# Squares in place of a Gram product, GpSimd for the shifted residual, and the second column half first, in the last stage of a four-layer kernel

## The chip, the core and the metric

The kernel runs on one NeuronCore of a Trainium2 chip. Its engines are TensorE (PE), VectorE (DVE), ScalarE (ACT), GpSimd (POOL) and SyncE (SP, which here only issues transfers). The metric is the device time of one launch in microseconds; less is better.

## The reference

The input x is one image of 256 channels by 32 x 32 positions. Four layers follow each other: a grouped convolution block with a mask (L0), a whitened low-rank gain (L1), an attention layer with batch norm and residual (L2), and the last one, which the change touches:

```python
def _L3_conv_ref(x, Wt, Wp, Wg, Wz, gn_w, gn_b):
    t, p, g = Wt x, Wp x, Wg x              # 128 x 1024 each
    y = _rbf_kernel(t, p, g)                # y = c0 + c1 t + c2 t^2, c from sums over g, g p, g p^2
    z = Wz y                                # 256 x 1024
    mu = mean(z)                            # over all of z
    var = mean((z - mu) ** 2)
    zn = (z - mu) * rsqrt(var + EPS)
    return zn * gn_w + gn_b + x             # gn_w, gn_b per channel
```

So the last stage needs two numbers over all of z before it can put anything out: the sum and the sum of squares.

## The kernel before

Channels lie on the 128 partitions in two tiles (m = 0, 1), positions along the free dimension, 1024 columns. `hs(h)` is a half of 512 columns, `qs(c)` a quarter of 256. Everything is written out by hand: each engine has its own instruction list, and semaphores (`wait_ge`, `then_inc`) alone order them. PSUM is `ps` with eight banks of 512 float32 columns.

The last stage, which is all that the change touches, goes like this. DVE makes y3 in four quarters (L878), each with its row sum in `y_sum`; half of the linear parts `lin` come from ACT (L571). z = Wz y has a bank for each tile m and half h (banks 0 to 3; `z3_at`), written in eight pieces of a quarter each (L1244, `Z3_PIECES`). The sum of z comes from the row sums of y3 and the column sum of Wz (ACT, L595, into `gn_st` column 0). The sum of squares is not taken from z: with the Gram matrix `gram` = Wz^T Wz, it is the sum over columns of y (gram y). PE makes U = gram y for each of the four quarters (L1251), DVE multiplies it by y3 and sums (`yu_piece`, L886, four pieces, into `yu_sum`), and L901 reduces the four into `gn_st` column 1. PE adds both over the partitions with a matrix of ones (L1257, the "sum product"; the product with `gn_eps`, L1254, goes ahead of it in the same accumulation). Then come the small steps: DVE `gn_nm` (minus the mean, L904), `gn_sums` (L905), `gn_ve` (L907, both inputs are columns of `gn_sums`), POOL raises it to the power -1/2 (`gn_rs`, L434), DVE `gn_s` (L913).

Meanwhile ACT makes `xg` = x3 + gb, the residual with both shifts, in two instructions of 128x1024 (L590), and, as soon as the mean is known, takes the mean from banks of z in place (L601, `zc_done`). The output is then z * gn_s + xg: six quarters on DVE straight from PSUM (L919, `OUT_DVE`); two quarters are scaled by ACT into `zn` (L606) and added to xg by POOL (L439), and ACT centres the two quarters beside them (L608). SP stores four quarters one by one and then two halves (`STORES`, L336). The first column half is put out first.

The order on each engine around this: on PE, U0, U1, one z3 piece (`Z3_EARLY`), U2, U3, the gn_eps product, two z3 pieces, the sum product, the five other z3 pieces. On DVE, y3 pieces 0 to 3, four yu pieces, the reduction, the small steps, the output. On ACT, lin pieces, xg of m = 0, `y_scaled`, xg of m = 1, the centring. On POOL nothing between `gb` (L431) and the power.

Of the kernel before, what the change touches and what calls it, by code (L numbers as in the profile page):

```python
# [10 lines left out]
P = 128  # L11
# [37 lines left out]
def build(nc, x, pack_a, pack_b, w2t, wz2t, w3t, wz3t, out):  # L49
# [6 lines left out]
    with ctx:  # L56
# [122 lines left out]
        yu_sum = sb("yu_sum", [P, 4])  # L179
# [102 lines left out]
        gns_done, gb_done, gnb_done, xg_ready = sem("gns_done"), sem("gb_done"), sem("gnb_done"), sem("xg_ready")  # L282
        zc_done, zn_done, o_dve, o_pool, out_done = (sem(s) for s in ("zc_done", "zn_done", "o_dve", "o_pool", "out_done"))
# [4 lines left out]
        Z3_PIECES = [(m, qs(2 * h + c)) for h in range(2) for m in range(KT) for c in range(2)]  # L288

        def z3_at(m, c):  # L290
# [4 lines left out]
        OUT_PIECES = [(0, qs(0), "dve"), (0, qs(1), "dve"), (1, qs(0), "dve"), (1, qs(1), "dve"),  # L295
                      (0, qs(2), "dve"), (0, qs(3), "pool"), (1, qs(3), "pool"), (1, qs(2), "dve")]
        STORES = [(0, qs(0)), (0, qs(1)), (1, qs(0)), (1, qs(1)), (0, hs(1)), (1, hs(1))]
        OUT_DVE, OUT_POOL = ([(m, c) for m, c, adder in OUT_PIECES if adder == a] for a in ("dve", "pool"))
        Z3_EARLY, Z3_BEFORE_SUMS = 1, 3
# [41 lines left out]
        def _(pool):  # L341
# [89 lines left out]
            nc.gpsimd.tensor_tensor(gb[:, :], gnb, bn_b[:, :], ALU.add).then_inc(gb_done, 1)  # L431

# [10 lines left out]
        def _(act):  # L443
# [144 lines left out]
            act.wait_ge(gb_done, 1)  # L588
            for m in range(KT):
                nc.scalar.activation(xg[:, m, :], x3[:, m, :], ACT.Identity, bias=gb[:, m:m + 1]).then_inc(xg_ready, 1)  # L590
                if m == 0:

                    act.wait_ge(wz3sum_ready, 1)
                    act.wait_ge(y3_ready, len(Y3_PIECES))
                    nc.scalar.activation(y_scaled[:, :], y_sum[:, :], ACT.Identity, scale=wz3_sum[:, 0:1],  # L595
                                         accum_out=gn_st[:, 0:1]).then_inc(gnst_done, 1)

            act.wait_ge(gnsum_done, 1)
            for m in range(KT):
                act.wait_ge(z3_done, 1 + Z3_PIECES.index((m, qs(1))))  # L600
                nc.scalar.activation(bank(Z3 + m), bank(Z3 + m), ACT.Identity, bias=gn_nm[:, 0:1]).then_inc(zc_done, 1)  # L601
            act.wait_ge(gns_done, 1)
            act.wait_ge(gnb_done, 1)
            for m in range(KT):
                act.wait_ge(z3_done, 1 + Z3_PIECES.index((m, qs(3))))
                nc.scalar.activation(zn[:, m, qs(3)], z3_at(m, qs(3)), ACT.Identity, scale=gn_s[:, m:m + 1],  # L606
                                     bias=gn_b[:, m:m + 1]).then_inc(zn_done, 1)
                nc.scalar.activation(z3_at(m, qs(2)), z3_at(m, qs(2)), ACT.Identity, bias=gn_nm[:, 0:1]).then_inc(zc_done, 1)  # L608
# [3 lines left out]
        def _(dve):  # L612
# [269 lines left out]
            def yu_piece(n):  # L882
                c = Y3_PIECES[n]
                dve.wait_ge(u_done, n + 1)
                dve.wait_ge(y3_ready, n + 1)
                nc.vector.scalar_tensor_tensor(out=gp[:, c], in0=ps[:, U[n], 0:c.stop - c.start], scalar=1.0, in1=y3[:, c],  # L886
                                               op0=ALU.mult, op1=ALU.mult, accum_out=yu_sum[:, n:n + 1]).then_inc(yu_done, 1)
# [10 lines left out]
            yu_piece(3)  # L898

            dve.wait_ge(yu_done, 4)  # L900
# [15 lines left out]
            for n, (m, c) in enumerate(OUT_DVE):  # L916
                if n > 0:
                    dve.wait_ge(zc_done, 1 + m + KT * (c.start // HALF))
# [7 lines left out]
        def _(pe):  # L926
# [314 lines left out]
            def z3_pieces(first, last):  # L1241
                for m, c in Z3_PIECES[first:last]:
                    pe.wait_ge(y3_ready, 1 + Y3_PIECES.index(c))
                    mm(z3_at(m, c), wz3_sb[:, ms(m)], y3[:, c], start=True, stop=True, skip_group_check=True).then_inc(z3_done, 1)  # L1244


            for n, c in enumerate(Y3_PIECES):
                if n == 2:
# [59 lines left out]
```

## Time and profile before

| | us |
|---|---|
| median of three runs | 93.32 (92.88 to 93.4) |
| the profiled execution's own time | 92.96 |
| its span | 90.9 |
| PE busy | 81.5 (90%) |
| DVE busy | 67.0 (74%) |
| ACT busy | 51.5 (57%) |
| POOL busy | 32.2 (35%) |

The span goes from the first to the last record of the trace; the profiled time has 2.06 us around it. A timeline row gives start and length in us, the engine, the line of the kernel, the operation, output<-input by the program's names, shapes, and how many instructions it merges (x2); in brackets stands the idle time before it and what ended it. PE is the matmul, PEld its weight load. A float32 product is two loads and two passes. Names are those of the memory, so y3 is shown as `y`, xg as `x_sb`, x3 as `v`, o_sb and gp as `z`, and t3q as `rb`.

### The profile page before, as it was taken

To read this page: it belongs to the slowest core of one execution; us is meant where nothing else is said; L and a number is where in the kernel's file an instruction comes from. 1 tells how busy PE (TensorE), PEld (TensorE's weight loads), DVE (VectorE), ACT (ScalarE), POOL (GpSimd) and SP (SyncE) were. 2 spreads that over 40 slices of the span, in tenths; PEclk is the share of its full clock that TensorE was granted. 3 is DMA by queue.
4 is the path that set the end of the run, shared out by engine and by line. 5 is a ranking of instruction groups with operands and counts; after the bars stand their busy time and mean duration, and the time that the engine had idled before them with its cause. 6 is when DMAs were issued, how large, how long until landed. Compare 5 with 4: busy or idle time off the path is not lost.

```text
span 90.9 us, 1337 instructions
## 1 busy us (share of the span) xinstructions
PE 81.5 (90%) x448; PEld 62.5 (69%) x450; DVE 67.0 (74%) x156; ACT 51.5 (57%) x96; POOL 32.2 (35%) x48
## 2 busy tenths in 40 slices
PE   3979999999986998999999999999998999999500
PEld 1323877683745886889898999999956888478300
DVE  5669965995587882999295759876699979695840
ACT  4153252991066839997794949810028537796630
POOL 6911373895304403911969552200040000001250
PEclk9999999999999999999999999999999999999997
DMA  1898000000000000000000000000000000000183
GB/s 20 337 398 310 0 0 0 0 0 0 0 4 0 7 0 0 0 0 0 7 4 0 0 0 0 0 0 7 0 0 0 0 0 0 0 0 0 48 288 130
DMA packets 2278, 3.54 MB, mean 39 GB/s; under 512 B 224, under 2 KB 1760, under 8 KB 2272
## 3 DMA queue, kind: packets, MB, share of 16 engines
q1 hardware_dynamic: 2128, 3.31, 10.1%
q10 hardware_dynamic: 144, 0.16, 0.6%
q8 instruction: 3, 0.05, 0.2%
q14 instruction: 3, 0.02, 0.1%
HBM read 2.42 MB, written 1.05 MB: 38 GB/s over the span
## 4 chain that ended last, share of the span: by engine, by line
PE 63%; DVE 10%; issue 6%; POOL 6%; ACT 5%; DMA 5%; ACTq 0%; DVEq 0%; POOLq 0%
PE ps L1126 13%; PE ps L1205 10%; PE ps L1108 8%; PE ps L1093 7%; PE ps L951 5%; DMA pa<-in_pack_a 5%; PE ps L1085 4%; POOL z_l L396 3%; PE ps L1251 2%; PE ps L940 2%; DVE bn_st L796 2%; PE ps L1012 2%; PE ps L931 2%; PE ps L1244 2%; DVE nmx L747 1%
## 5 line engine op out<-in xcount | busy, mean ns | idle before, releaser
L747 DVE TENSOR_REDUCE nmx<-ps 128x1 f32<-128x1024 f32 x8 | 9.8, 1222 | 5.6 <-PE ps L1093 5.6
L522 ACT CAST et_h<-ps 128x512 fp32r<-128x512 f32 x16 | 8.6, 589 | 3.5 <-PE ps L1108 2.9
L628 DVE TENSOR_TENSOR et_l<-ps,et_h 128x512 fp32r<-128x512 f32 x16 | 10.2, 681 | 0.4 <-ACT et_h L522 0.4
L516 ACT ACTIVATE ex<-ps,nmx 128x1024 f32<-128x1024 f32 x8 | 9.1, 1132 | 1.7 <-DVE nmx L747 1.7
L931 PE MATMUL ps<-warm 128*128 128x512 bf16 x22 | 7.1, 464 | 1.5 <-POOL warm L342 1.4
L1108 PE MATMUL ps<-ident,ex 128*128 128x128 f32 x64 | 8.4, 274 | 0.0
L1108 PEld LDWEIGHTS ps<-ident,ex 128*128 128x128 f32 x64 | 7.3, 140 | 1.0 <-issue 0.2
L422 POOL TENSOR_TENSOR v<-x_sb,z 128x512 f32<-128x512 f32 x4 | 5.2, 1303 | 5.1 <-ACT x_sb L528 5.0
L1085 PE MATMUL ps<-p_h,t_h 128*128 128x512 f32 x16 | 6.6, 414 | 0.3 <-ACT ex L516 0.3
L1093 PE MATMUL ps<-p_l,t_h 128*128 128x512 f32 x16 | 6.3, 395 | 0.0
L1093 PE MATMUL ps<-p_h,t_l 128*128 128x512 f32 x16 | 6.3, 393 | 0.0
L931 PEld LDWEIGHTS ps<-warm 128*128 128x128 bf16 x24 | 2.7, 118 | 4.5 <-issue 2.2
L414 POOL TENSOR_SCALAR ex<-ex,rinv 128x1024 f32<-128x1024 f32 x4 | 4.5, 1127 | 3.5 <-DVE rinv L767 3.5
L434 POOL TENSOR_TENSOR gn_rs<-gn_ve,mhalf 128x1 f32<-128x1 f32 x1 | 0.5, 547 | 14.5 <-DVE gn_ve L907 14.5
L1126 PE MATMUL ps<-et_l,g_h 128*128 128x256 f32 x32 | 5.1, 287 | 0.0
L993 PE MATMUL ps<-z_h,w_h 128*128 128x512 f32 x12 | 5.1, 422 | 0.0
L994 PE MATMUL ps<-z_h,w_l 128*128 128x512 f32 x12 | 4.7, 392 | 0.0
L1205 PE MATMUL ps<-z_h,w_h 128*128 128x256 f32 (+1 forms) x16 | 4.2, 346 | 0.4 <-ACT z_h L568 0.4
L1126 PE MATMUL ps<-et_h,g_h 128*128 128x256 f32 x32 | 4.6, 284 | 0.0
L428 POOL TENSOR_TENSOR bn_rs<-bn_ve,mhalf 128x1 f32<-128x1 f32 x2 | 1.1, 552 | 9.7 <-DVE bn_ve L809 9.7
L1126 PEld LDWEIGHTS ps<-et_l,g_h 128*128 128x128 f32 x32 | 4.4, 189 | 0.1
L1126 PE MATMUL ps<-et_h,g_l 128*128 128x256 f32 x32 | 4.5, 282 | 0.0
(202 smaller groups left out, 208.0 us busy)
## 6 DMA issues: line engine op xcount, KB each, us to landing
x_sb<-in_x SPq DMA_DIRECT2D x2, 512.0 KB, 4.6
out<-z SPq DMA_DIRECT2D x4, 128.0 KB, 2.0
out<-z SPq DMA_DIRECT2D x2, 256.0 KB, 2.5
w2t_sb<-in_w2t SPq DMA_DIRECT2D x1, 384.0 KB, 5.6
w3t_sb<-in_w3t SPq DMA_DIRECT2D x1, 384.0 KB, 5.9
pb<-in_pack_b SPq DMA_DIRECT2D x1, 164.0 KB, 5.0
pa<-in_pack_a ACTq DMA_DIRECT2D x1, 152.0 KB, 4.3
wz_sb<-in_wz2t SPq DMA_DIRECT2D x1, 128.0 KB, 5.5
```

Of the source, the lines that this page charges most:

```text
L422: nc.gpsimd.tensor_tensor(v[:, m, hs(h)], v0[:, m, hs(h)], z[:, m, hs(h)], ALU.add).then_inc(v_ready, 1)
L516: nc.scalar.activation(ex[:, i % 2, :], pair(SCORE[i]), ACT.Exp, bias=nmx[:, i:i + 1], accum_out=rsum[:, i:i + 1]).then_inc(ex_done, 1)
L522: nc.scalar.copy(et_h[:, b * HT:(b + 1) * HT, ms(i)], bank(TRANS + b).rearrange("p (j n) -> p j n", j=HT)).then_inc(eth_ready, 1)
L628: return nc.vector.tensor_tensor(dst, src, as32(high), ALU.subtract)
L747: nc.vector.tensor_reduce(nmx[:, i:i + 1], pair(SCORE[i]), axis=AX.X, op=ALU.max, negate=True).then_inc(mx_done, 1)
L931: mm(bank(b), warm[:, 0:P], warm[:, :], start=True, stop=True)
L993: mm(bank(b[h]), w2_h[:, k, cols], z_h[:, k, hs(h)], start=(k == 0), stop=False)
L1085: mm(b, t2_h[:, ms(i)], p2_h[:, hs(h)], start=True, stop=False)
L1093: j = mm(b, tpart[:, ms(i)], ppart[:, hs(h)], start=False, stop=(n == 1))
L1108: k = nc.tensor.transpose(ps[:, TRANS + b, ms(j)], ex[:, i % 2, ms(b * HT + j)], ident[:, :])
L1126: i = mm(ps[:, WSUM[q], qs(q % 2)], gpart[:, j, :], epart[:, j, qs(q)], start=(s == 0), stop=(s == W_PRODUCTS - 1), skip_group_check=True)
L1205: i = mm(ps[:, L3_BANKS[h][q], c.start - h * HALF:c.stop - h * HALF], w[:, k, (GCOL, PCOL, TCOL)[q]], xp[:, k, c], start=(n == 0 and k == ...
```

## The change

It does four things in the last stage.

- The U product of column quarter 1 and its DVE piece are dropped (`U_PIECES`); in their place ACT squares the two z3 pieces of that quarter (m = 0, 1) out of PSUM and sums them (`zsq_done`, into columns 3 and 4 of `yu_sum`, now five wide). DVE's reduction waits for both.
- The z3 pieces of quarter 1 are made first and both early (`Z3_EARLY` 2, `Z3_BEFORE_SUMS` 4), then those of half 1, and those of quarter 0 last, behind ACT's reads of their banks.
- xg goes from ACT to POOL, as a tensor_scalar (add gb, multiply by 1.0) of 128x1024 for each m, behind `gb` and the fourth y3 piece and ahead of the power in POOL's list.
- The halves are exchanged in the output: half 1 (quarters 2 and 3) is put out first, half 0 last.

```diff
...
         gram = sb("gram", [P, PR])
         wz3_sum = sb("wz3_sum", [P, 1])
         y_sum = sb("y_sum", [P, 4])
-        yu_sum = sb("yu_sum", [P, 4])
+        yu_sum = sb("yu_sum", [P, 5])
         y_scaled = sb("y_scaled", [P, 4])
         gn_st = sb("gn_st", [P, 2])
         gn_eps = sb("gn_eps", [P, 2])
...
         z3_done, gram_done, gram_read, wz3sum_ready, u_done, yu_done, gnst_done, gnavg_done, gnsum_done, gnve_done, gnrs_done = (
             sem(s) for s in ("z3_done", "gram_done", "gram_read", "wz3sum_ready", "u_done", "yu_done", "gnst_done", "gnavg_done", "gnsum_done", "gnve_done", "gnrs_done"))
         gns_done, gb_done, gnb_done, xg_ready = sem("gns_done"), sem("gb_done"), sem("gnb_done"), sem("xg_ready")
+        zsq_done = sem("zsq_done")
         zc_done, zn_done, o_dve, o_pool, out_done = (sem(s) for s in ("zc_done", "zn_done", "o_dve", "o_pool", "out_done"))
         Z_ORDER, ZA_ORDER, STATS_ORDER = (0, 2, 1, 3), (2, 1, 3), (0, 2, 3, 1)
         ACT_Z, POOL_Z = (0, 3), (2, 1)
         Y3_PIECES = [qs(c) for c in range(4)]
-        Z3_PIECES = [(m, qs(2 * h + c)) for h in range(2) for m in range(KT) for c in range(2)]
+        Z3_SQUARED = [(m, qs(1)) for m in range(KT)]
+        Z3_PIECES = Z3_SQUARED + [(m, qs(2 + c)) for m in range(KT) for c in range(2)] + [(m, qs(0)) for m in range(KT)]
+        U_PIECES = (0, 2, 3)
         def z3_at(m, c):
             h = c.start // HALF
             return ps[:, Z3 + 2 * h + m, c.start - h * HALF:c.stop - h * HALF]
-        OUT_PIECES = [(0, qs(0), "dve"), (0, qs(1), "dve"), (1, qs(0), "dve"), (1, qs(1), "dve"),
-                      (0, qs(2), "dve"), (0, qs(3), "pool"), (1, qs(3), "pool"), (1, qs(2), "dve")]
-        STORES = [(0, qs(0)), (0, qs(1)), (1, qs(0)), (1, qs(1)), (0, hs(1)), (1, hs(1))]
+        OUT_PIECES = [(0, qs(2), "dve"), (0, qs(3), "dve"), (1, qs(2), "dve"), (1, qs(3), "dve"),
+                      (0, qs(0), "dve"), (0, qs(1), "pool"), (1, qs(1), "pool"), (1, qs(0), "dve")]
+        STORES = [(0, qs(2)), (0, qs(3)), (1, qs(2)), (1, qs(3)), (0, hs(0)), (1, hs(0))]
         OUT_DVE, OUT_POOL = ([(m, c) for m, c, adder in OUT_PIECES if adder == a] for a in ("dve", "pool"))
-        Z3_EARLY, Z3_BEFORE_SUMS = 1, 3
+        Z3_EARLY, Z3_BEFORE_SUMS = 2, 4
         W_PRODUCTS = 3 * NT
         CONV2_ROWS = (slice(0, ROWS // 2), slice(ROWS // 2, ROWS))
...
             pool.wait_ge(bnb_done, KT)
             nc.gpsimd.tensor_tensor(gb[:, :], gnb, bn_b[:, :], ALU.add).then_inc(gb_done, 1)
+            pool.wait_ge(gb_done, 1)
+            pool.wait_ge(x3_ready, len(X3_PIECES))
+            pool.wait_ge(y3_ready, len(Y3_PIECES))
+            for m in range(KT):
+                nc.gpsimd.tensor_scalar(xg[:, m, :], x3[:, m, :], gb[:, m:m + 1], 1.0, ALU.add, ALU.mult).then_inc(xg_ready, 1)
+
             pool.wait_ge(gnve_done, 1)
             nc.gpsimd.tensor_tensor(gn_rs[:, :], gn_ve[:, :], mhalf[:, 0:1], ALU.pow).then_inc(gnrs_done, 1)
...
                 nc.scalar.activation(t3q[:, hs(h)], bank(tb), ACT.Square).then_inc(t3q_ready, 1)
             lin_piece(3)
-            act.wait_ge(gb_done, 1)
-            for m in range(KT):
-                nc.scalar.activation(xg[:, m, :], x3[:, m, :], ACT.Identity, bias=gb[:, m:m + 1]).then_inc(xg_ready, 1)
-                if m == 0:
-
-                    act.wait_ge(wz3sum_ready, 1)
-                    act.wait_ge(y3_ready, len(Y3_PIECES))
-                    nc.scalar.activation(y_scaled[:, :], y_sum[:, :], ACT.Identity, scale=wz3_sum[:, 0:1],
-                                         accum_out=gn_st[:, 0:1]).then_inc(gnst_done, 1)
+            for n, (m, c) in enumerate(Z3_SQUARED):
+                act.wait_ge(z3_done, n + 1)
+                nc.scalar.activation(gpp[:, qs(n)], z3_at(m, c), ACT.Square, accum_out=yu_sum[:, 3 + n:4 + n]).then_inc(zsq_done, 1)
+            act.wait_ge(wz3sum_ready, 1)
+            act.wait_ge(y3_ready, len(Y3_PIECES))
+            nc.scalar.activation(y_scaled[:, :], y_sum[:, :], ACT.Identity, scale=wz3_sum[:, 0:1],
+                                 accum_out=gn_st[:, 0:1]).then_inc(gnst_done, 1)
             act.wait_ge(gnsum_done, 1)
             for m in range(KT):
-                act.wait_ge(z3_done, 1 + Z3_PIECES.index((m, qs(1))))
-                nc.scalar.activation(bank(Z3 + m), bank(Z3 + m), ACT.Identity, bias=gn_nm[:, 0:1]).then_inc(zc_done, 1)
+                act.wait_ge(z3_done, 1 + Z3_PIECES.index((m, qs(3))))
+                nc.scalar.activation(bank(Z3 + KT + m), bank(Z3 + KT + m), ACT.Identity, bias=gn_nm[:, 0:1]).then_inc(zc_done, 1)
             act.wait_ge(gns_done, 1)
             act.wait_ge(gnb_done, 1)
             for m in range(KT):
-                act.wait_ge(z3_done, 1 + Z3_PIECES.index((m, qs(3))))
-                nc.scalar.activation(zn[:, m, qs(3)], z3_at(m, qs(3)), ACT.Identity, scale=gn_s[:, m:m + 1],
+                act.wait_ge(z3_done, 1 + Z3_PIECES.index((m, qs(0))))
+                nc.scalar.activation(zn[:, m, qs(1)], z3_at(m, qs(1)), ACT.Identity, scale=gn_s[:, m:m + 1],
                                      bias=gn_b[:, m:m + 1]).then_inc(zn_done, 1)
-                nc.scalar.activation(z3_at(m, qs(2)), z3_at(m, qs(2)), ACT.Identity, bias=gn_nm[:, 0:1]).then_inc(zc_done, 1)
+                nc.scalar.activation(z3_at(m, qs(0)), z3_at(m, qs(0)), ACT.Identity, bias=gn_nm[:, 0:1]).then_inc(zc_done, 1)
         @block.vector
...
                                                op0=ALU.mult, op1=ALU.add, accum_out=y_sum[:, n:n + 1]).then_inc(y3_ready, 1)
-            def yu_piece(n):
+            def yu_piece(i):
+                n = U_PIECES[i]
                 c = Y3_PIECES[n]
-                dve.wait_ge(u_done, n + 1)
+                dve.wait_ge(u_done, i + 1)
                 dve.wait_ge(y3_ready, n + 1)
                 nc.vector.scalar_tensor_tensor(out=gp[:, c], in0=ps[:, U[n], 0:c.stop - c.start], scalar=1.0, in1=y3[:, c],
-                                               op0=ALU.mult, op1=ALU.mult, accum_out=yu_sum[:, n:n + 1]).then_inc(yu_done, 1)
+                                               op0=ALU.mult, op1=ALU.mult, accum_out=yu_sum[:, i:i + 1]).then_inc(yu_done, 1)
             lin_piece(0)
             y3_piece(0)
...
             yu_piece(0)
             yu_piece(1)
             yu_piece(2)
-            yu_piece(3)
-
-            dve.wait_ge(yu_done, 4)
+
+            dve.wait_ge(yu_done, 3)
+            dve.wait_ge(zsq_done, len(Z3_SQUARED))
             nc.vector.reduce_sum(gn_st[:, 1:2], yu_sum[:, :], axis=AX.X).then_inc(gnst_done, 1)
             dve.wait_ge(gnavg_done, 1)
...
             dve.wait_ge(gns_done, 1)
             for n, (m, c) in enumerate(OUT_DVE):
                 if n > 0:
-                    dve.wait_ge(zc_done, 1 + m + KT * (c.start // HALF))
+                    dve.wait_ge(zc_done, 1 + m + KT * (1 - c.start // HALF))
                 nc.vector.scalar_tensor_tensor(out=o_sb[:, m, c], in0=z3_at(m, c), scalar=gn_s[:, m:m + 1], in1=xg[:, m, c],
                                                op0=ALU.mult, op1=ALU.add).then_inc(o_dve, 1)
                 if n == 0:
...
             def z3_pieces(first, last):
                 for m, c in Z3_PIECES[first:last]:
                     pe.wait_ge(y3_ready, 1 + Y3_PIECES.index(c))
+                    if c == qs(0):
+                        pe.wait_ge(zsq_done, m + 1)
                     mm(z3_at(m, c), wz3_sb[:, ms(m)], y3[:, c], start=True, stop=True, skip_group_check=True).then_inc(z3_done, 1)
-            for n, c in enumerate(Y3_PIECES):
-                if n == 2:
+            for i, n in enumerate(U_PIECES):
+                c = Y3_PIECES[n]
+                if i == 1:
                     z3_pieces(0, Z3_EARLY)
                 pe.wait_ge(y3_ready, n + 1)
                 mm(ps[:, U[n], 0:c.stop - c.start], gram[:, :], y3[:, c], start=True, stop=True).then_inc(u_done, 1)
```

## Rows read from the trace of the kernel before

**Rows 1.** The page: span, and share of each engine in the chain.
```profile
span 90.9 us, 1337 instructions
...
PE 63%; DVE 10%; issue 6%; POOL 6%; ACT 5%; DMA 5%; ACTq 0%; DVEq 0%; POOLq 0%
```

**Rows 2.** The chain of waits, 74 to 91 us: start, length, piece.
```profile
79.36 1.13 PE ps L1251 x4
...
82.96 0.16 PE ps L1257 x2
...
87.11 0.48 DVE z L919
```

**Rows 3.** Timeline of PE and PEld in short windows, 80.3 to 83.5 us.
```profile
80.33 0.59 PE L1244 MATMUL ps<-y,wz_sb 128*128 128x256 f32 x2
...
81.06 0.81 PE L1251 MATMUL ps<-y,gram 128*128 128x256 f32 x3
...
82.15 0.81 PE L1244 MATMUL ps<-y,wz_sb 128*128 128x256 f32 x3
...
82.58 0.38 PE L1244 MATMUL ps<-y,wz_sb 128*128 128x256 f32 x1
...
82.72 0.30 PEld L1257 LDWEIGHTS ps<-gn_st,ones_w 128*128 128x128 f32 x2 [0.16 <-DVE gn_st L901]
...
82.79 0.31 PE L1257 MATMUL ps<-gn_st,ones_w 128*128 128x2 f32 x2
...
82.93 0.19 PEld L1244 LDWEIGHTS ps<-y,wz_sb 128*128 128x128 f32 x1
...
82.96 0.89 PE L1244 MATMUL ps<-y,wz_sb 128*128 128x256 f32 x3
```

**Rows 4.** Timeline of DVE, 81.0 to 87 us.
```profile
81.01 0.08 DVE L878 DVE_READ_ACCUMULATOR y<-rb,cf,ex 128x1 f32 x1
81.01 0.42 DVE L886 SCALAR_TENSOR_TENSOR z<-ps,y 128x256 f32<-128x256 f32 x1
...
82.04 0.42 DVE L886 SCALAR_TENSOR_TENSOR z<-ps,y 128x256 f32<-128x256 f32 x1
...
82.50 0.16 DVE L901 TENSOR_REDUCE gn_st<-yu_sum 128x1 f32<-128x4 f32 x1
...
83.40 0.22 DVE L907 SCALAR_TENSOR_TENSOR gn_ve<-gn_sums,gn_nm 128x1 f32<-128x1 f32 x1
...
85.17 1.65 DVE L919 SCALAR_TENSOR_TENSOR z<-ps,gn_s,x_sb 128x256 f32<-128x256 f32 x4
```

**Rows 5.** ACT: timeline, and L590 by tile (ns: min/median/max, first and last start).
```profile
76.77 0.60 ACT L585 ACTIVATE rb<-ps 128x512 f32<-128x512 f32 x1
...
L590 ACT ACTIVATE x_sb<-v,gb x2: 1132/1134/1136, 80.0 to 81.5; 128x1024 f32<-128x1024 f32 x2
...
81.39 0.19 ACT L595 ACTIVATION_READ_ACCUMULATOR y_scaled<-y_sum,wz_sum 128x1 f32 x1
...
83.33 1.24 ACT L601 ACTIVATE ps<-ps,gn_nm 128x512 f32<-128x512 f32 x2 [0.72 <-DVE gn_nm L904]
...
85.82 0.44 ACT L608 ACTIVATE ps<-ps,gn_nm 128x256 f32<-128x256 f32 x1
```

**Rows 6.** POOL: two lines (ns: min/median/max, first and last start), and timeline.
```profile
L414 POOL TENSOR_SCALAR ex<-ex,rinv x4: 1122/1126/1133, 46.4 to 56.1; 128x1024 f32<-128x1024 f32 x4
...
L390 POOL TENSOR_SCALAR z<-x_sb x2: 1492/1496/1499, 16.2 to 17.7; 128x512 f32<-128x512 f32 x2
...
83.70 0.55 POOL L434 TENSOR_TENSOR gn_rs<-gn_ve,mhalf 128x1 f32<-128x1 f32 x1 [14.46 <-DVE gn_ve L907]
```

**Rows 7.** Timelines of POOL and DVE, 20 to 22 us and 46 us.
```profile
20.37 1.30 POOL L396 TENSOR_TENSOR z_l<-z,z_h 128x512 fp32r<-128x512 f32 x1
...
20.48 1.20 DVE L710 SCALAR_TENSOR_TENSOR z_mv<-z_mv 128x1 f32<-128x1 f32 x1
...
46.23 1.27 DVE L628 TENSOR_TENSOR et_l<-ps,et_h 128x512 fp32r<-128x512 f32 x2
```

## Prediction

> **What bounds the kernel now.** I read the page first [rows 1]. PE is 63% of the chain that ended last. That is an average over 90.9 us; the change lies in the last 12 us, so I read the chain of waits there next [rows 2]. The reader is to see three stretches. From 79.36 to 83.12 the chain runs through PE with no idle piece: U products, z3 products, the eps product, two z3 products, the sum product (L1257). Then comes a string of tiny steps, DVE gn_nm, gn_sums, gn_ve, then POOL's power, then DVE gn_s. The third is the output: DVE, ACT's zn and centring, DVE's last piece at 87.11, and the stores, which end with the span.
>
> Who really releases the sum product decides the case, and two views seem to disagree. The timeline of PEld says that its weight load was idle for 0.16 us until DVE's gn_st and began at 82.72 [rows 3]; DVE's own timeline shows four L886 pieces back to back, the first at 81.01 and the last at 82.04, and then the reduction, ending 82.50 + 0.16 = 82.66 [rows 4]. Read alone, that makes DVE the bound, and one piece less (starts 1.03 / 3 = 0.34 us apart) a gain of some 0.35 us. But the passes of the matmuls say otherwise [rows 3]. Each z3 product is two passes, and of the three passes ahead of the sum product the first starts at 82.15 and the last at 82.58, one every 0.21 us; the next slot is 82.79, exactly when L1257 starts. Its load was done early enough that it cost nothing: for the next product the load stands at 82.93 and the pass at 82.96, 0.03 us apart, while here it is 0.07 us. So PE's own queue and DVE's gn_st arrive within some 0.04 us of each other.
>
> **The change part by part.**
>
> 1. U product of quarter 1 and its DVE piece removed, z3 for (1, q1) brought forward. On PE, up to the sum product: before, U0, U1, one z3, U2, U3, eps, two z3. After, U0, two z3, U2, U3, eps, two z3. All but eps have 256 columns, each has two passes, and the count ahead of the sum product is eight both times; the times that set their pace are unchanged too: U2 needs the third y3 piece as before, and U3 follows it at PE's own pace: the three passes from 81.06 (U2's second, U3's two) take 0.81 us, as the three from 82.15 do [rows 3], so they start at 81.06, 81.27 and 81.49. So the sum product still cannot start before 82.79. Saved on PE: 0.
>
> On DVE one piece goes, but not all of its 0.35 us comes back. U2's second pass starts at 81.06 and one pass takes 0.38 us (82.58), so U2 is done at 81.44, and U3 at 81.06 + 0.81 = 81.87 [rows 3]. The quarter-2 piece can thus start about 81.47, the quarter-3 piece about 81.91 rather than 82.04; the reduction, 0.46 us behind the start of the last piece before, goes from 82.50 to 82.37 and ends at 82.53. So DVE gains 0.13 us, and PE's slot at 82.79 hides all of it. Bounds: 0 if PE's slots are what they seem, 0.04 us if the load's lateness had cost something, 0.35 us if PE were no bound at all. I take 0, since the slots are seen one by one.
>
> 2. ACT squares two z3 quarters. No row has a Square of 128x256 out of PSUM. From below it is the centring of a quarter, 0.44 us; from above the Square of 128x512, 0.60 us; and the read of the accumulator is 0.19 us beside it [rows 5]. The second z3 quarter ends at 80.33 + 0.59 = 80.92 [rows 3], where U1 and one z3 ended before. ACT is free then: its xg started at 80.0 [rows 5]. First square from 80.54 (the first z3 product takes U1's place and ends about 0.43 us ahead of the second), second from about 81.0, done with its read by 81.0 + 0.60 + 0.19 = 81.8 at most. Then y_scaled, some 0.4 us with its own read of 0.19 [rows 5], by 82.2. DVE wants both by 82.37, PE by 82.72. Both are hidden, with 0.2 us and more to spare; if that cover were gone, each microsecond late would cost one. The new wait of DVE on the squares stands in front of the reduction, with the sum's readers gn_nm, gn_sums and gn_ve queued behind it. PE's new waits on the squares stand behind the sum product and are met 1 us before.
>
> 3. xg leaves ACT. Its two instructions of 1.13 us end at 82.6, and ACT has nothing to do until 83.33 [rows 5]. Saved: 0. It is only what makes room for the squares.
>
> 4. xg goes to POOL, ahead of the power in its queue. This is the one part on or near the path. The start is set by the wait on the fourth y3 piece, done at 81.09 [rows 4]; POOL starts 0.08 us behind a release (gn_ve 83.62, power 83.70 [rows 4, 6]), so 81.17. What does POOL take for 128x1024, one input, add a per-partition scalar and multiply by 1.0? The trace has no add-multiply. Nearest is the multiply-add with a per-partition scalar, the same shape and types, four times between 1.122 and 1.133 us. Far from them is the maximum with one operation, 1.496 us for only 512 columns, which would be 2.99 us for 1024 [rows 6]. I take 1.13: two arithmetic operations, same operands. Two of them end at 81.17 + 2 x 1.13 = 83.43.
>
> The Trainium skill (GPSIMD Engine Reference, section on side-by-side cycle accounting) says that a body of at most two ALU operations an element runs at about 1.03 cycles an element, at a clock of 1.2 GHz; an estimate from it is 0.88 us for 1024 elements and some dispatch, so by it any two arithmetic operations cost what the multiply-add does, and the sum stays as it is.
>
> Who is behind xg? First the power, due at 83.70: 0.2 us of slack. Second, less plainly, DVE's gn_ve (due 83.40, 0.22 us), through the memory port. The trace has the case [rows 7]: at 20.48 a one-column scalar_tensor_tensor on DVE with both inputs in SBUF (L710) took 1.20 us instead of the 0.22 of gn_ve, and ended at 21.68, while POOL's two-input L396 ran from 20.37 to 21.67. So such a DVE instruction ends about 0.01 us after POOL's. gn_ve is of that kind (gn_sums twice), gn_nm, gn_sums and the L886 pieces are not, as they read PSUM and at most one SBUF input. DVE's et_l pieces, PSUM and SBUF, took 1.27 us for two beside the first of those POOL multiply-adds, at 46.4 [rows 6, 7], 0.64 each as elsewhere, so the remaining pieces keep their times. gn_ve then ends at the later of 83.62 (its own time) and 83.44: 83.62. Cost 0, with 0.18 us left; past that, each microsecond of xg costs one, since the power follows gn_ve. DVE's gn_s, which waits for xg too, follows the power and has more room.
>
> The Trainium skill (SBUF — State Buffer, Who interferes with whom) speaks against this change: a DVE instruction with two SBUF inputs and a GpSimd instruction that reads SBUF lock each other out of one port for their whole length. By that rule, the trace agrees (1.20 against 0.22 us), gn_ve is the instruction that it would hold.
>
> 5. Halves exchanged. Same eight products, six DVE pieces, two POOL pieces, six stores of the same sizes. The one difference: ACT's second centring (L601) now reads a bank completed by the second product behind the sum product, with passes at about 83.47 and 83.69 (three passes from 82.96 end at 83.85, 0.38 behind the start of the third), so it ends about 84.07; before, it began at 83.33 + 1.24 - 0.65 = 83.92 [rows 3, 5]. It ends some 0.15 us later, at 84.7; DVE wants it for its third output piece, the second of the four from 85.17, at about 85.58 [rows 4]. Cost 0. After the sum product four products are left, not five, so PE ends 0.4 us earlier, off the path. From gn_s on, the tail is the same.
>
> **Sum.** 0 (PE) + 0 (ACT) + 0 (xg) + 0 (order) = 0 against the profiled run's 92.96 us (its span 90.9, and 2.06 around it). The median of the three runs shown is 93.32, 0.36 above it, so I predict 93.3.
>
> **The rivals.**
>
> A, faster: DVE, not PE, released the sum product, as the idle note of its weight load says. Then the 0.13 us that the pieces really save, at most 0.35, goes to the end: 93.19 to 92.97. For it speaks the note at 82.72; against it the pass slots. Even in full it is 0.38%, under the 0.5% that a measurement of this kernel can tell from no change. And it needs xg to be off POOL by 83.27, which the 83.43 above already forbids: gn_ve would end at 83.44 and leave 0.18 us at most.
>
> B, slower: the add-multiply on POOL does not run at the multiply-add's pace. It decides from 1.22 us an instruction (83.61 - 81.17, halved; gn_ve ends 0.01 behind xg). At the maximum's pace, 2.99 us, xg ends at 87.15; gn_ve or the power waits for it, and the power starts at about 87.2 in place of 83.70: + 3.5, 96.8. In between, 1.5 us each gives 84.17 and + 0.6, 93.9. For it: the one POOL tensor_scalar that is no multiply-add takes 2.6 times as long an element. Against it: that one is a maximum and has a single operation.
>
> C, slower by a little: gn_sums (a copy out of PSUM, 83.21) is held by the port as gn_ve would be. Then it ends at 83.44, gn_ve starts at about 83.5 and ends at 83.7: + 0.1, not to be measured. No row shows such a copy beside POOL.
>
> **How the numbers follow.** No change, with C in it: 0.66. A: 0.10. B at the full price: 0.17. Something between (1.25 to 1.6 us an instruction, or squares late): 0.07. The range for 8 in 10 takes in all but the full B: 92.8 (A with the 0.2 us that the runs scatter) to 94.0 (1.5 us each). Faster by over 0.5%: 0.06, from A together with scatter. Slower by over 0.5%: 0.17 + 0.06 = 0.23. Within: 0.71.
>
> **What would show it.** Right: the sum product at about 82.79 behind a weight load that is now ahead of it; gn_st's reduction ends near 82.53; two POOL rows for xg of 1.13 us, from 81.17 to 83.4; gn_ve stretched a little beyond 0.22 or not at all; the power at 83.70; the last DVE output piece at 87.11. Wrong: a sum product at 82.6 or before (A), xg rows of 1.25 us and more with the power right behind them (B), a Square on ACT that ends after 82.4, or a longer gap between gn_st and the load.

## The result and the profile after

The changed kernel takes 92.28 us (median of 10 runs) against 93.33 for the kernel before (10 runs), a ratio of 0.9919 with a 95% interval of 0.9892 to 0.9946 (the quotient of the two medians is 0.989). Measured again with the last runs it was 0.9909 (0.9875 to 0.9942). So it is some 0.8% faster, where no change was forecast. The profiled execution took 92.31 us with a span of 90.6, so 1.71 us lie around the span; before, it was 92.96 and 90.9, so 2.06.

First the page of the changed kernel: its span and the busy time and count of each engine.

```profile
span 90.6 us, 1340 instructions
PE 81.0 (89%) x448; PEld 62.1 (69%) x448; DVE 66.9 (74%) x154; ACT 50.4 (56%) x98; POOL 34.5 (38%) x50
```

Before, DVE had 156 busy instructions and POOL 48. These two counts will matter more than the busy times. Next the timelines of PE, PEld and DVE in the changed kernel, around the sum product (now L1268; [rows 3, 4] before).

```profile
82.47 0.38 PE L1254 MATMUL ps<-y,wz_sb 128*128 128x256 f32 x1
82.69 0.28 PE L1268 MATMUL ps<-gn_st,ones_w 128*128 128x2 f32 x2
...
82.48 0.40 PEld L1268 LDWEIGHTS ps<-gn_st,ones_w 128*128 128x128 f32 x2
...
80.90 0.08 DVE L885 DVE_READ_ACCUMULATOR y<-rb,cf,ex 128x1 f32 x1
...
81.80 0.42 DVE L894 SCALAR_TENSOR_TENSOR z<-ps,y 128x256 f32<-128x256 f32 x1
...
82.27 0.16 DVE L909 TENSOR_REDUCE gn_st<-yu_sum 128x1 f32<-128x5 f32 x1
...
83.27 0.22 DVE L915 SCALAR_TENSOR_TENSOR gn_ve<-gn_sums,gn_nm 128x1 f32<-128x1 f32 x1
...
84.25 0.23 DVE L921 TENSOR_SCALAR gn_s<-pb,gn_rs 128x2 f32<-128x2 f32 x1 [0.77 <-POOL gn_rs L443]
```

The last y3 piece stood between 80.75 and 81.53 us in the profiles of all runs below, moved by what happens ahead of the last stage. So I count from the start of its accumulator read (80.90 here, 81.01 before). The sum product follows it by 1.79 us, by 1.78 before: the weight load is now early (82.48), and the product still waits for PE's slot, 0.22 us behind the pass at 82.47. The reduction follows by 1.37 us instead of 1.49. gn_s follows by 3.35 instead of 3.37. The chain up to the output has gained 0.02 us.

Then the new work, by tile (ns: min/median/max, first and last start), and POOL's output pieces in its timeline.

```profile
L599 ACT ACTIVATE z<-ps x2: 385/385/385, 80.4 to 80.9; 128x256 f32<-128x256 f32 x2
L599 ACT ACTIVATION_READ_ACCUMULATOR z<-ps x2: 196/196/196, 80.7 to 81.1; 128x1 f32 x2
...
L440 POOL TENSOR_SCALAR x_sb<-v,gb x2: 1122/1124/1125, 81.2 to 82.3; 128x1024 f32<-128x1024 f32 x2
...
83.57 0.55 POOL L443 TENSOR_TENSOR gn_rs<-gn_ve,mhalf 128x1 f32<-128x1 f32 x1 [0.16 <-DVE gn_ve L915]
86.28 1.41 POOL L448 TENSOR_TENSOR z<-z,x_sb 128x256 f32<-128x256 f32 x2 [2.17 <-ACT z L613]
```

The squares take 0.39 us each, xg 1.12 us each on POOL, gn_ve is not held. One thing is off: POOL's first output piece starts 2.03 us behind gn_s. Before it was 86.06 - 84.38 = 1.68. DVE's last output piece kept its place, 2.73 us behind gn_s in both.

So the gain is not in the change's own chain. It lies largely in the two stretches that I had taken as fixed: the tail from gn_s to the end of the span, 90.6 - 84.25 = 6.3 us instead of 6.5, and the time around the span. The last store shows what the tail is made of. Its issue on SP's queue and its time to landing, first before, then in the changed kernel:

```profile
87.66 0.33 SPq L336 DMA_DIRECT2D out<-z  x1
...
out<-z SPq DMA_DIRECT2D x1, 256.0 KB, 2.8
```

```profile
87.89 0.38 SPq L339 DMA_DIRECT2D out<-z  x1
...
out<-z SPq DMA_DIRECT2D x1, 256.0 KB, 2.3
```

It is issued 3.28 us behind gn_s before and 3.64 in the changed kernel: there it stands behind POOL's late output pieces, the last of which ends at 87.69 us, and behind the store ahead of it, whose issue lasts until 87.79. But it lands 2.8 us after its issue before and 2.3 in the changed kernel. So the changed kernel loses some 0.35 us ahead of the last store and gains some 0.5 us in it. The DMA view from 88 us to the end shows the tail. First the kernel before, then the changed one: GB/s in 40 equal slices, then the queues.

```profile
GB/s 246 355 437 382 410 410 328 355 410 301 492 382 410 382 300 328 410 300 219 55 27 27 27 27 27 27 27 0 0 0 0 0 0 0 0 0 0 0 0 0
...
q14 instruction: 1, 0.01, 1.5%
```

```profile
GB/s 14 14 0 123 246 369 423 382 382 410 437 410 328 301 383 382 410 410 437 437 328 301 137 28 0 0 0 0 0 0 0 0 0 0 0 0 0 0 0 0
...
q1 hardware_dynamic: 296, 0.53, 47.1%
```

Before, the last seven slices at work, of 0.075 us each, run at 27 GB/s, which is one packet of 2 KB in each slice, where the slices of full work run at 300 to 490. So packets go one at a time for 0.5 us ("lone packets" from here on), as if one of the 16 DMA engines worked alone after the others were done. And an instruction fetch (q14, 8 KB) lies among the last stores, at 88.8 us; its share of 1.5% of 16 engines over 3 us is 0.7 us. In the changed kernel no fetch is in this stretch (it is at 86.9) and no engine is left alone.

### The profile page after: what moved, and what is told of

Read it like the earlier page. It is cut to its first block, busy times and chain, and to the rows that moved or that the text cites. A ratio compares the mean times of both kernels' runs of the same rounds, so it can differ in the third digit from the quotient of the medians.

```text
span 90.6 us, 1340 instructions
## 1 busy us (share of the span) xinstructions
PE 81.0 (89%) x448; PEld 62.1 (69%) x448; DVE 66.9 (74%) x154; ACT 50.4 (56%) x98; POOL 34.5 (38%) x50
## 4 chain that ended last, share of the span: by engine, by line
PE 64%; DVE 9%; issue 7%; POOL 6%; DMA 5%; ACT 4%; POOLq 1%; DVEq 0%; ACTq 0%
PE ps L1134 13%; PE ps L1213 10%; PE ps L1116 8%; PE ps L1101 7%; PE ps L959 5%; DMA pa<-in_pack_a 5%; PE ps L1093 4%; POOL z_l L399 3%; PE ps L948 2%; PE ps L1254 2%; DVE bn_st L803 2%; PE ps L1020 2%; PE ps L1262 2%; PE ps L939 2%; DVE nmx L754 1%
## 5 line engine op out<-in xcount | busy, mean ns | idle before, releaser
L440 POOL TENSOR_SCALAR x_sb<-v,gb 128x1024 f32<-128x1024 f32 x2 | 2.2, 1124 | 12.1 <-DVE y L885 12.1
```

## The experiments

"Distance" is a run's reported time less its span, as the mean of its executions; "tail" is from gn_s to the end of the span; "lag" is from gn_s to POOL's first output piece. The expectations count all records of an engine, waits included: DVE 183 and POOL 70 before, 181 and 73 after. One of the waits ahead of xg is a record of its own, which is why POOL has three more and not two.

| kernel | DVE, POOL records | ratio (95%) | distance | tail | lag | fetch |
|---|---|---|---|---|---|---|
| before (two profiles) | 183, 70 | 1 | 2.09 | 6.51, 6.43 | 1.68 | 88.8 |
| changed (two profiles) | 181, 73 | 0.9919, 0.9909 | 1.75 | 6.31, 6.29 | 2.03 | 86.9 |
| swap_only | 183, 70 | 1.0055 (1.0032 to 1.0078) | 2.09 | 6.97 | 1.68 | 89.1 |
| pool_only | 183, 73 | 1.0003 (0.9978 to 1.0028) | 2.09 | 6.26 | 2.01 | 87.4 |
| no_swap | 181, 73 | 0.9936 (0.9912 to 0.9961) | 1.72 | 6.28 | 2.03 | 87.7 |
| before_pool3 | 183, 73 | 0.9961 (0.9930 to 0.9993) | 2.09 | 6.26 | 2.01 | 87.3 |
| before_act2_sem | 183, 70 | 0.9986 (0.9954 to 1.0018) | 2.09 | 6.61 | 1.68 | 88.9 |
| after_dve2 | 183, 73 | 0.9964 (0.9933 to 0.9995) | 2.13 | 6.15 | 2.01 | 87.0 |
| after_pe2 | 181, 73 | 0.9968 (0.9930 to 1.0006) | 1.75 | 6.21 | 2.03 | 87.9 |
| before_dve_less2 | 181, 70 | 1.0005 (0.9972 to 1.0038) | 1.72 | 6.53 | 1.67 | 88.9 |
| before_pool3_dve_less2 | 181, 73 | 0.9966 (0.9940 to 0.9992) | 1.73 | 6.30 | 2.01 | 87.4 |
| swap_pool3 | 183, 73 | 0.9997 (0.9968 to 1.0027) | 2.10 | 6.23 | 2.02 | 87.1 |
| before_dve16 | 199, 70 | 0.9977 (0.9945 to 1.0009) | 1.73 | 6.60 | 1.67 | 85.3, 88.9 |
| after_pool10 | 181, 83 | 0.9930 (0.9902 to 0.9959) | 1.74 | 5.88 | 1.67 | 52.2 |
| after_z3_pool10 | 181, 83 | 0.9878 (0.9840 to 0.9917) | 1.76 | 5.88 | 1.68 | 52.4 |
| after_pool1 | 181, 74 | 0.9884 (0.9840 to 0.9928) | 1.76 | 5.87 | 1.67 | 82.6 |

Spans scatter by 1 us and more between executions of one kernel, so a ratio of a few tenths of a percent says little by itself. Distance is the sharp measure: the executions of kernels with 183 DVE records lie at 2.02 to 2.17 (72, and 118 more of the kernel before that ran beside them, at 2.02 to 2.16), those with 181 or 199 at 1.68 to 1.81 (89), and none between. The tail is read from one profile for each run; profiles with the same POOL count differ by 0.1 to 0.2 us, swap_only apart.

### One part alone, one part undone

The kernel before, unchanged:

> The unchanged kernel, run against itself. In the first profile the last store ended with one DMA engine alone: 0.7 us of packets behind all others, after an instruction fetch of 8 KB at 88.8 us that took 0.71 us among the stores. Theory F (the fetch collides with the last stores): the fetch is again near 88.8, the lone packets are again there, span 90.8 to 91.1, and span to reported time 2.0 us as before. Rival R (the first profile was one of a wide scatter): fetch and lone packets differ from profile to profile, and the distance from span to time is 1.75 as in the changed kernel. Time ratio 1.000 by both.

The ratio was 1.0014 (0.9989 to 1.0038). Fetch, lone packets and distance came back: they belong to the kernel, not to the one profile.

The exchange of halves alone:

```diff
-        Z3_PIECES = [(m, qs(2 * h + c)) for h in range(2) for m in range(KT) for c in range(2)]
+        Z3_PIECES = [(0, qs(1))] + [(m, qs(2 + c)) for m in range(KT) for c in range(2)] + [(1, qs(1))] + [(m, qs(0)) for m in range(KT)]
...
-        OUT_PIECES = [(0, qs(0), "dve"), (0, qs(1), "dve"), (1, qs(0), "dve"), (1, qs(1), "dve"),
...
+        OUT_PIECES = [(0, qs(2), "dve"), (0, qs(3), "dve"), (1, qs(2), "dve"), (1, qs(3), "dve"),
...
```

> The kernel before with the column halves exchanged and nothing else: four U products, xg on ACT. Theory S (putting the second half out first is what gains, through the stores): ratio 0.992, the stores end earlier by 0.3 us against the last DVE piece. Theory F (instruction fetch): no instruction was added or taken on POOL, so the fetch stays at 88.8 and the ratio is 1.000. Theory P (the sum product comes earlier by pieces saved): 1.000.

Slower by 0.55%, which no theory had; the fetch took longer here, and the lone packets came later. Of its DMA view from 88 to 92 us, GB/s in slices of 0.1 us, the queue's line and the time to landing of the last store:

```profile
GB/s 338 267 103 287 430 369 348 389 430 369 369 410 348 369 389 389 226 41 0 0 0 0 20 20 20 20 41 20 20 0 0 0 0 0 0 0 0 0 0 0
...
q14 instruction: 1, 0.01, 1.8%
...
out<-z SPq DMA_DIRECT2D x1, 256.0 KB, 3.3
```

1.8% of 16 engines over 4 us is 1.15 us (1.18 in the trace), and the store took 3.3 us to land, where the last one before took 2.8. Between the other stores' packets and the lone ones only the fetch is under way: it runs from 89.11 to 90.29 us, the others' packets end at 89.81, and eight packets of 2 KB follow from 90.29 to 90.93, one behind the other. So the packets that came last seem to have waited for the end of the fetch. Theory S is out.

xg on POOL alone, ACT keeping `y_scaled`:

```diff
+            for m in range(KT):
+                nc.gpsimd.tensor_scalar(xg[:, m, :], x3[:, m, :], gb[:, m:m + 1], 1.0, ALU.add, ALU.mult).then_inc(xg_ready, 1)
...
-                nc.scalar.activation(xg[:, m, :], x3[:, m, :], ACT.Identity, bias=gb[:, m:m + 1]).then_inc(xg_ready, 1)
```

> The kernel before with xg on POOL and nothing else: four U products, no squares, first half out first. POOL gets two instructions and some waits more, ACT two fewer. Theory F (a POOL instruction count moves an instruction fetch away from the last stores): the fetch is at about 87.0, no lone packets at the end, ratio 0.992. Theory S (order of halves): 1.000. By the prediction's sum: xg ends 2.2 us behind the fourth y3 piece, the power is not held, ratio 1.000.

Tail 6.26, so 0.2 us shorter, with a fetch at 87.4 and a lag of 2.01; the timed ratio, 1.0003 (0.9978 to 1.0028), did not show it.

The changed kernel with outputs, stores and centring in the old order of halves:

```diff
-        Z3_PIECES = Z3_SQUARED + [(m, qs(2 + c)) for m in range(KT) for c in range(2)] + [(m, qs(0)) for m in range(KT)]
+        Z3_PIECES = Z3_SQUARED + [(m, qs(0)) for m in range(KT)] + [(m, qs(2 + c)) for m in range(KT) for c in range(2)]
...
```

> The changed kernel with the halves in the old order: squares on ACT, three U products, xg on POOL, the first half out first (its four z3 quarters ahead of the sum product). Theory F: fetch at 87.0 and ratio 0.992 as the changed kernel. Theory S: the gain is gone, 1.000. Theory P (pieces saved, sum product 0.03 us earlier against y3): 0.9995 to 1.000.

The ratio was 0.9936: the gain stays without the exchange, and the distance stays short. What this kernel has that pool_only has not is the squares part, and with it two DVE records fewer.

### Counts instead of work

Three idle instructions on POOL:

```diff
+            for i in range(3):
+                nc.gpsimd.memset(spare[:, i:i + 1], 0.0)
             pool.wait_ge(gnve_done, 1)
```

> The kernel before with three one-column memsets more on POOL, in its idle time behind gb; xg stays on ACT. In the runs so far the last instruction fetch stood at 88.7 to 89.1 where POOL had 70 instructions, and at 86.9 to 87.7 where it had 73, and there POOL's first output piece began 0.45 us behind its wait's end instead of 0.11. Theory N (the number of POOL instructions alone does both): fetch near 87.3, lag 0.45, no lone packets at the end, distance from span to time 2.09. Rival X (the work of xg on POOL does it): fetch 88.7, lag 0.11. Ratio by N 0.997 to 1.002, as xg on POOL alone gave 1.000.

Three idle memsets do all that xg on POOL did: fetch 87.3, lag 2.01, tail 6.26. Some lone packets stayed (27 GB/s for 0.4 us). Theory N holds, X is out.

Two idle instructions on ACT, and a semaphore:

```diff
+            for i in range(2):
+                nc.scalar.copy(spare[:, i:i + 1], warm[:, 0:1])
...
+        unused = sem("unused")
```

> The kernel before with two one-column copies more on ACT at the start and one semaphore more, unused. The distance from span to time was 2.09 in all kernels with four U products and 1.74 in both with three. If it hangs on ACT's instruction count (123 against 121) or on the number of semaphores: 1.74 and ratio 0.9965. If on DVE's or PE's list: 2.09 and ratio 1.000.

Distance 2.09: neither ACT's count nor the number of semaphores.

The changed kernel with two idle instructions on DVE, at its start:

```diff
+            for i in range(2):
+                nc.vector.memset(spare[:, i:i + 1], 0.0)
```

> The changed kernel with two one-column memsets more on DVE at the start, so that DVE has as many instructions as before (183 for 181). If the distance from span to time hangs on DVE's count: 2.09, and ratio 0.9955 in place of 0.992. Otherwise 1.74 and 0.992 to 0.9935.

Distance 2.13: two DVE instructions more take back all that the changed kernel had gained outside the trace, and the ratio goes back from 0.9919 to 0.9964 (0.9933 to 0.9995). The other candidate is PE's count:

```diff
-WARM_START, WARM_CONV1, WARM_GRAM, WARM_BN, WARM_Z3 = 9, 1, 3, 5, 6
+WARM_START, WARM_CONV1, WARM_GRAM, WARM_BN, WARM_Z3 = 10, 1, 3, 5, 6
```

> The changed kernel with one warm product more at the start (its load and one pass: PE has 945 records as before, 943 in the changed kernel). If the distance from span to time hangs on PE's count: 2.09, and ratio 0.9955. Otherwise 1.74 and 0.992 to 0.9935.

Distance 1.75: not PE. (Its ratio, 0.9968, missed the 0.992 to 0.9935 expected, with spans of 91.15 us in the median: in its profile the last y3 piece came at 81.53, late by what lies ahead of the last stage.)

Two DVE instructions fewer in the kernel before, by merged zero fills:

```diff
-            for c in c1_h + c1_l:
-                nc.vector.tensor_copy(c, zeros.rearrange("p (r c) -> p r c", c=PADC)).then_inc(pad_zero, 1)
+            for t in (et_h, et_l):
+                nc.vector.tensor_copy(t[:, 0:2, 0:ROWS * PADC], zeros.unsqueeze(1).broadcast_to([P, 2, ROWS * PADC])).then_inc(pad_zero, 1)
```

> The kernel before with two DVE instructions fewer: the four zero fills of the padded convolution inputs at the start become two of twice the size; nothing else is touched. Theory D (the time outside the trace hangs on the number of DVE instructions, 181 or 183): distance from span to time 1.75 in place of 2.09, ratio 0.9965. If the squares or the dropped U product themselves do it: 2.09 and 1.000.

The distance fell to 1.72 as expected, but the time did not (1.0005): the spans of these executions were longer (median 91.25 us for 90.8). In the profiled one, a short one, the last y3 piece came at 80.84 us for 80.79 in before_again, and the tail is 6.53 for 6.43, which makes 0.15 us; whether the rest is a cost of the merged fills or scatter is open.

Both edits of counts together in the kernel before (the merged fills, and on POOL):

```diff
+            for i in range(3):
+                nc.gpsimd.memset(spare[:, i:i + 1], 0.0)
```

> The kernel before with both: three one-column memsets more on POOL, two DVE instructions fewer by merged zero fills. It has none of the four parts of the change. Theory ND (instruction counts carry the gain): fetch near 87.3, distance 1.75, ratio 0.992 to 0.9935, as the changed kernel's 0.9919. If the change's own work carries it: 0.997 to 1.000.

Distance 1.73, tail 6.30, fetch 87.4: all three marks of the changed kernel, in a kernel with none of its parts. The ratio, 0.9966, is short of the 0.992 to 0.9935 expected, again with spans no shorter than before. It is also no better than the 0.9961 of the three memsets alone, although the distance is 0.36 us shorter. So the counts make the marks, but only 0.3 us of the changed kernel's gain of 0.76 us appears in this kernel's time.

The exchange of halves (the diff of swap_only) with the same three memsets:

> The halves exchanged and nothing else (1.0055 alone), with three one-column memsets more on POOL. If what the exchange costs is the instruction fetch among the last stores: fetch near 87.3, no lone packets, ratio 0.996, as the kernel before with the three memsets (0.9961). If the exchange itself costs (the memory that is written last): 1.001 or more.

Tail 6.23 for 6.97, and 6.26 without the exchange: with the fetch moved, the exchange costs nothing in the tail. What swap_only lost there was the fetch among the last stores. The ratio, 0.9997 (0.9968 to 1.0027), lies between the two that were expected and does not decide by itself.

### Where the fetches are

The kernel before with sixteen memsets more on DVE at an idle place in the loop over the score tiles:

```diff
+                if i == 3:
+                    for j in range(16):
+                        nc.vector.memset(spare_v[:, j:j + 1], 0.0)
                 if i + 2 < NT:
                     row_max(i + 2)
```

> The kernel before with sixteen one-column memsets more on DVE in an idle stretch near 43.5 us (199 records for 183). Theory F (the 0.35 us outside the trace are an instruction fetch of DVE's behind its last instructions): with sixteen more that fetch comes inside the span, a new one of 8 KB shows ahead of 88 us, and the distance from span to time falls to 1.75. If more instructions only make the end longer: 2.1 or more and no new fetch.

The distance fell to 1.73 with sixteen more, as with two fewer, and a fetch that no other kernel has appeared. The queue's line of its DMA view from 84 to 87 us (the kernel before has none there):

```profile
q14 instruction: 1, 0.01, 0.8%
```

Only DVE's list was lengthened, so I take it for a fetch of DVE's next block. In the kernel before it would then come behind the span, where no view reaches, and with 181 records DVE would not come to it at all. That the distance hangs on DVE's count is shown; that the 0.35 us are this fetch was not seen, and is what fits both ends. The ratio, 0.9977 (0.9945 to 1.0009), shows little of it: as in the two kernels with the merged fills, the spans did not stay where the sum wants them (91.0 us for 90.9 in the median here, 91.25 and 90.8 for 90.8 there). That a shorter distance comes out in the whole time is seen in the changed kernel, and undone with after_dve2; these three don't show it.

The Trainium skill (Runtime: NRT & Kernel Launch, Instruction fetch mechanics) says that each sequencer fetches the next block of its program by DMA while it executes the current one, and that the cost of crossing a block is mostly hidden. The trace agrees on the fetches (in the kernel before three of 8 KB on queue q14 and three of 16 KB on q8); on the cost it differs at the end of this kernel, where the tail is 6.15 to 6.97 us with a fetch of 8 KB behind 86 us, and 5.88 without one.

The changed kernel with ten memsets more on POOL:

```diff
+            for i in range(10):
+                nc.gpsimd.memset(spare[:, i:i + 1], 0.0)
```

> The changed kernel with ten one-column memsets more on POOL in its idle time behind gb. Theory N: the fetch and the lag of 0.45 us belong to a place in POOL's list; ten instructions earlier it lies in the idle time around 70 us, the lag at the output piece falls to 0.11, the last store is issued at 0.55 us behind the start of DVE's last piece in place of 0.7 to 0.9, span 0.15 to 0.3 shorter: ratio 0.989 to 0.9905. If the lag comes from xg having been on POOL: 0.45 stays, 0.992.

Fetch at 52 us, lag 1.67, tail 5.88. The ratio, 0.9930 (0.9902 to 0.9959), did not reach the 0.989 to 0.9905 expected, as the spans scattered from 90.1 to 90.9 us. Then the changed kernel as it is, and with a single memset, side by side:

> The changed kernel again. By what the profiles show (0.03 us in the chain, 0.2 to 0.3 in the tail, 0.34 outside the trace) ratio 0.993 to 0.994 to the kernel before, first measured 0.9919; gn_s 3.35 behind the last y3 piece, 6.3 from gn_s to the end of the span, distance 1.75.

```diff
+            nc.gpsimd.memset(spare[:, 0:1], 0.0)
```

> The changed kernel with one one-column memset more on POOL. In the kernel with late xg, which has one POOL instruction more (74), the fetch lay at 83.0 and the tail was 5.88 us, as with ten more. Theory N: one is enough here too: fetch ahead of 86 us, lag at POOL's output 0.11, 5.88 from gn_s to the end; 0.4 us under after_again, ratio 0.989 to 0.990.

Both against the same runs of the kernel before: 0.9909 (0.9875 to 0.9942) and 0.9884 (0.9840 to 0.9928), medians 92.23 and 92.07. The intervals overlap, the profiles don't: tail 6.29 and 5.87. POOL's timeline with one memset more, and GB/s from 86 us:

```profile
86.28 1.48 POOL L451 TENSOR_TENSOR z<-z,x_sb 128x256 f32<-128x256 f32 x2 [1.81 <-ACT z L616]
...
GB/s 0 41 295 328 311 74 238 352 328 131 270 360 303 123 279 344 311 140 344 426 344 426 377 344 393 377 410 360 312 49 0 0 0 0 0 0 0 0 0 0
```

gn_s was at 84.61 here, so the lag is 1.67; no engine is left alone, and there is no q14 in this stretch.

### The steps of the sum

One z3 product fewer ahead of the sum product with the ten memsets:

```diff
-        Z3_EARLY, Z3_BEFORE_SUMS = 2, 4
+        Z3_EARLY, Z3_BEFORE_SUMS = 2, 3
```

> The changed kernel with ten memsets on POOL (0.993 alone) and one z3 product fewer ahead of the sum product (Z3_BEFORE_SUMS 3 for 4). If PE's queue was what released the sum product in the changed kernel: it starts about 0.2 us earlier against the last y3 piece (1.58 in place of 1.79), now released by gn_st, and gn_s follows 3.15 behind y3 in place of 3.35; ratio 0.990 to 0.991. If DVE released it: 1.79 and 3.35 stay, 0.993.

The timeline of PE, PEld and DVE in that kernel:

```profile
82.35 0.19 PEld L1272 LDWEIGHTS ps<-gn_st,ones_w 128*128 128x128 f32 x1 [0.46 <-DVE gn_st L913]
82.35 0.27 PE L1272 MATMUL ps<-gn_st,ones_w 128*128 128x2 f32 x1
...
82.78 0.16 DVE L916 TENSOR_SCALAR gn_nm<-ps 128x1 f32<-128x1 f32 x1 [0.48 <-PE ps L1272]
...
84.13 0.23 DVE L925 TENSOR_SCALAR gn_s<-pb,gn_rs 128x2 f32<-128x2 f32 x1 [0.85 <-ACT ps L612]
```

The sum product now starts 1.58 us behind y3 and is released by gn_st: PE's queue had been the bound in the changed kernel. gn_nm comes 2.01 us behind y3 instead of 2.11. But gn_s stays at 3.36: it now waits for ACT's centring (L612), whose z3 product was the one put behind. So the reserve is there, and needs another order to be used. The ratio of 0.9878 (0.9840 to 0.9917) is the lowest measured; the profile shows nothing gained up to gn_s, only the tail and the distance.

The same edit in the kernel before:

```diff
-        Z3_EARLY, Z3_BEFORE_SUMS = 1, 3
+        Z3_EARLY, Z3_BEFORE_SUMS = 1, 2
```

> The kernel before with one z3 product fewer ahead of the sum product (Z3_BEFORE_SUMS 2 for 3). By the prediction PE and gn_st arrive within 0.04 us of each other, so a shorter queue gains at most 0.04 us: the sum product 1.75 behind the last y3 piece in place of 1.78, gn_s 3.33 in place of 3.37. If PE alone was the bound: 1.57 and 3.16.

The sum product starts at 1.70, but gn_nm, the one that counts, at 2.13 in both, and gn_s at 3.37: nothing gained, within the 0.04 us given. In this kernel DVE's gn_st holds the product as soon as PE's queue is shorter. Less DVE work alone moved gn_nm by 0.02 to 0.03 us (the changed kernel), a shorter queue alone by 0, both together by 0.12 (after_z3_pool10).

xg on POOL held back in the changed kernel:

```diff
             pool.wait_ge(y3_ready, len(Y3_PIECES))
+            pool.wait_ge(yu_done, 2)
```

> The changed kernel with xg on POOL held until the second of the three DVE pieces is done, some 0.85 us later. By the prediction xg ends near 3.25 us behind the last y3 piece, DVE's gn_ve, due at 2.37, stretches from 0.22 to about 0.9 us and ends with xg, the power follows 0.08 behind it, and gn_s comes at 4.0 behind y3 in place of 3.35. If the port does not hold gn_ve: gn_ve 0.22 us, but the power is still queued behind xg.

DVE and POOL in the timeline of that kernel:

```profile
83.20 0.96 DVE L916 SCALAR_TENSOR_TENSOR gn_ve<-gn_sums,gn_nm 128x1 f32<-128x1 f32 x1
...
81.94 2.22 POOL L441 TENSOR_SCALAR x_sb<-v,gb 128x1024 f32<-128x1024 f32 x2 [12.87 <-DVE z L895]
84.25 0.55 POOL L444 TENSOR_TENSOR gn_rs<-gn_ve,mhalf 128x1 f32<-128x1 f32 x1
```

gn_ve ends at 84.16, with POOL's xg, and takes 0.96 us; the power follows, and gn_s comes at 4.09 behind y3 (4.0 expected). In its one timed run the kernel still took 92.55 us: its wait is POOL's 74th record, the fetch lay at 83.0, and the tail was 5.88.

## Why the prediction was wrong

The working up to gn_s held. Part 1: the sum product did not move (1.79 for 1.78), DVE's reduction came 0.12 us earlier (0.13 forecast), and the two queue tests show PE and DVE as bounds within hundredths of each other, as read. Part 2: squares of 0.39 us, under the 0.44 to 0.60 taken as bounds, and hidden. Part 4: xg took 1.12 us an instruction, gn_ve was not held, and held when xg came later, so rival B did not occur and the slack was real. It was thinner than forecast: POOL started 0.29 us behind the accumulator read and not 0.16, so xg ended at 83.41, 0.08 us ahead of gn_ve's own end (83.49) and not 0.18. The order's cost up to gn_s was 0. Rival A gave the right sign in the wrong place: the chain up to gn_s yields 0.02 us of its 0.13 to 0.35.

The step that failed is the sum's frame. "From gn_s on, the tail is the same" was wrong: the tail fell from 6.5 to 6.3 us. "2.06 around it" was carried over as a constant: it fell from 2.09 to 1.75. I had costed every instruction by the engine that runs it and by its queue, and none by its place in the program. The change takes two records from DVE and adds three to POOL, and each of the two numbers followed its count in kernels without any of the change's work. Counting 0.02 + 0.2 + 0.34 gives 0.56 us, 0.6%, of the 0.76 us (interval 0.5 to 1.0) measured; the remaining 0.2 us is inside the interval, and I don't assign it. Open is also why the kernel before, given both counts, gained only 0.3 us.

The range failed at its low end, 92.8, for the same reason, and the 0.71 for no change counted only what the last stage's chain could do. The trace of before did show a sign: a fetch in the stretch of the last stores, and one engine's rate for half a microsecond behind all others, which I had not looked at.

## What to carry to other kernels

Look at the last microseconds of the DMA view before taking the tail as fixed: an instruction fetch among the last stores, or one engine's rate left at the end, is time that a single added or removed instruction can move. When a small edit changes an engine's number of instructions, compare the time around the span and the tail before crediting the edit; undo it with an idle instruction on the same engine. And when a stage's small steps start at exactly the pace of another engine's passes, shorten that engine's queue as a test before removing work elsewhere.

## What the runs showed of the hardware

- The fetch goes with the length of POOL's list: at 88.7 to 89.1 us with 70 records, 86.9 to 87.9 with 73, 82.6 to 83.0 with 74, 52 with 83. With 73 POOL's first output piece also starts 0.35 us late, in all nine profiles (lag 2.01 to 2.03 for 1.67), and it still pays, because the last store lands sooner (2.3 to 2.5 us for 2.8 to 3.3).
- A fetch of 8 KB took 0.3 to 1.2 us, and where it fell among the last stores, lone packets ended 0.5 to 1.1 us behind all others. In swap_only the eight lone ones began at the instant at which the fetch ended (90.29 us), which points to one DMA engine that had the fetch ahead of them.
- The kernel with 183 DVE records takes 0.35 us more outside the span than with 181 or with 199 (2.02 to 2.17 for 1.68 to 1.81).
- A one-column scalar_tensor_tensor with two SBUF inputs took 0.96 us beside POOL's tensor_scalar, in place of 0.22, and ended with it (after_xg_late).
